# Three node stages of a graph network: inverse roots by Newton steps on VectorE, one group behind, and an ELU in another form

## What was changed

- The inverse root of a group is made on VectorE alone: a start value from the bits of `var` (shift right, subtract from a constant), three Newton steps of three instructions, and `nmr` at the end: 12 small instructions where there were 4, and ScalarE's Ln and Exp are gone. They run one group later, in pieces between the large instructions of the next group (`root_steps`), and so do the attention terms and the last sum (`attention_steps`, `out_steps`).
- `bend` comes one iteration later (group i-2 in iteration i), and TensorE's order follows; the loops have one more iteration.
- The ELU becomes exp(-relu(-z)) + max(z - 1, -1): ScalarE makes relu(-z), z - 1 and then exp of the negated relu (three instructions for two), and VectorE ends it with max(z - 1, -1) + e. No offset is left, so the matmul with -1, the copy of the weights that it needs, `less8` and the pass over x1 go.
- `ta_in` and `d0_in` are merged into `w_in`, so the waits on `w_in` wait for 29 transfers where they waited for 22. The zeros for clearing PSUM are bf16.

```diff
-        vcol = sb("vcol", [P, 8])
-        W4 = sb("W4", [P, 4 * P])
-        minus = sb("minus", [P, P])
-        less8 = sb("less8", [P, H2])
+        vcol = sb("vcol", [P, 15])
+        zero = sb("zero", [P, 512], BF16)
         inv = sb("inv", [P, NB, H])
         nmr = sb("nmr", [P, NB])
         var = sb("var", [P, NB])
...
-            act.wait_ge(S("ta_in"), 16 * 6)
+            act.wait_ge(S("w_in"), 16 * N_W_IN)
...
-                    blocks, n_ = slice(4 * g, min(4 * g + 4, NB)), k * NG + g
-                    act.wait_ge(S("var"), 3 + n_ + 1)
-                    act.activation(rstd[:, blocks], var[:, blocks], ACT.Ln).then_inc(S("std"), 1)
-                    act.wait_ge(S("std"), 3 + 2 * n_ + 1)
-                    act.activation(rstd[:, blocks], rstd[:, blocks], ACT.Exp, scale=-0.5).then_inc(S("std"), 1)
                     act.wait_ge(S("nmr"), k * NG + g + 1)
                     for b in range(4 * g, min(4 * g + 4, NB)):
                         a = act.activation(nodes[1][:, b, :], nodes[1][:, b, :], ACT.Identity, bias=nmr[:, b:b + 1], scale=rstd[:, b:b + 1])
@@ -714,8 +707,11 @@
                     else:
                         if (k - 1) * NG + g >= 2:
                             act.wait_ge(S("gT"), k * NG + g - 1)
-                        act.activation(expo[g % 2][:, 0:n], bank(g)[:, 0:n], ACT.Exp, bias=bias, scale=w)
-                        act.activation(fl(nodes[1])[:, 4 * g * P:4 * g * P + n], bank(g)[:, 0:n], ACT.Relu, bias=bias, scale=w).then_inc(S("bent"), 1)
+                        e = expo[g % 2][:, 0:n]
+                        act.activation(e, bank(g)[:, 0:n], ACT.Relu, bias=vcol[:, 10 + k:11 + k], scale=vcol[:, 7 + k:8 + k]).then_inc(S("below"), 1)
+                        act.activation(fl(nodes[1])[:, 4 * g * P:4 * g * P + n], bank(g)[:, 0:n], ACT.Identity, bias=vcol[:, 12 + k:13 + k], scale=w)
+                        act.wait_ge(S("below"), (k - 1) * NG + g + 1)
+                        act.activation(e, e, ACT.Exp, scale=-1.0).then_inc(S("bent"), 1)
...
-                    a = act.activation(bank(i)[:, 0:n], W4[:, 0:n], ACT.Copy, scale=0.0)
+                    a = act.activation(bank(i)[:, 0:n], zero[:, 0:n], ACT.Copy)
...
-                if l == 1:
-                    pe.matmul(bank(g)[:, 0:nb * P], minus[:, :], W4[:, 0:nb * P], start=True, stop=False, skip_group_check=True)
                 for j in range(nb):
                     b = 4 * g + j
-                    pe.matmul(bank(g)[:, j * P:(j + 1) * P], nodes[0][:, b, :], Wx[:, 0:P], start=(l == 0), stop=True, skip_group_check=True)
+                    pe.matmul(bank(g)[:, j * P:(j + 1) * P], nodes[0][:, b, :], Wx[:, 0:P], start=True, stop=True)
...
             def finish(k):
-                for g in range(NG + 1):
-                    if g < NG:
-                        if k == 0:
-                            if g == 0:
-                                y_group(0)
-                            if g + 1 < NG:
-                                y_group(g + 1)
+                if k == 0:
+                    y_group(0)
+                for i in range(NG + 2):
+                    if k == 0 and i + 1 < NG:
+                        y_group(i + 1)
+                    if k > 0 and i < NG:
+                        residual(k - 1, i)
+                    if i >= 2:
+                        if i == 2 and k < 2:
+                            pe.wait_ge(S("Wx"), k + 1)
+                        if k < 2:
+                            next_hw(k, i - 2)
                         else:
-                            residual(k - 1, g)
-                    if g > 0:
-                        if k < 2:
-                            if g == 1:
-                                pe.wait_ge(S("Wx"), k + 1)
-                            next_hw(k, g - 1)
-                        else:
-                            back(g - 1)
-                    if g < NG:
-                        normed_T(k, g)
+                            back(i - 2)
+                    if 1 <= i <= NG:
+                        normed_T(k, i - 1)
...
                 pe.wait_ge(S("res"), l + 1)
-                if l == 0:
-                    pe.wait_ge(S("Wx"), 2)
-                    pe.matmul(bank(7)[:, 0:H2], ones[:, :], Wx[:, P:P + H2], start=True, stop=True).then_inc(S("small"), 1)
...
+            def did(instruction):
+
+                c.did(instruction)
+                return c.n
+
+            def root_steps(k, g):
+
+                blocks = slice(4 * g, min(4 * g + 4, NB))
+                x, r, t = var[:, blocks], rstd[:, blocks], rsq[:, blocks]
+                m = did(v.tensor_scalar(t.bitcast(I32), x.bitcast(I32), 1, None, ALU.arith_shift_right))
+                yield
+                c.wait(m)
+                m = did(v.tensor_scalar(r.bitcast(I32), t.bitcast(I32), -1.0, 1597463007.0, ALU.mult, ALU.add))
+                yield
+                for _ in range(3):
+                    c.wait(m)
+                    m = did(v.tensor_tensor(t, r, r, ALU.mult))
+                    yield
+                    c.wait(m)
+                    m = did(v.scalar_tensor_tensor(t, t, -0.5, x, ALU.mult, ALU.mult))
+                    yield
+                    c.wait(m)
+                    m = did(v.scalar_tensor_tensor(r, t, 1.5, r, ALU.add, ALU.mult))
+                    yield
+                c.wait(m)
+                v.scalar_tensor_tensor(nmr[:, blocks], mv[:, blocks, 0], -1.0, r, ALU.mult, ALU.mult).then_inc(S("nmr"), 1)
+                yield
+
+            def nothing():
+                return iter(())
+
+            def run(steps, n=99):
+                for _ in range(n):
+                    next(steps, None)
+
             def finish(k):
 
                 l = k - 1
-                after = {}
-                for i in range(NG + 2):
-                    g, blocks = i, slice(4 * i, min(4 * i + 4, NB))
+                made = {}
+                for i in range(NG + 3):
+                    blocks = slice(4 * i, min(4 * i + 4, NB))
                     n = blocks.stop - blocks.start
-                    if g < NG:
+                    root = root_steps(k, i - 1) if 1 <= i <= NG else nothing()
+                    last = nothing()
+                    if i >= 3:
+                        last = attention_steps(k, i - 3) if k < 2 else out_steps(i - 3)
+                    if i == NG:
+                        run(root)
+                    if i < NG:
                         m = nodes[1][:, blocks, :]
-                        got = bank(g)[:, 0:n * P].rearrange("p (b f) -> p b f", f=P)
+                        got = bank(i)[:, 0:n * P].rearrange("p (b f) -> p b f", f=P)
+                        if 1 <= i:
+                            c.wait(made[i - 1])
                         if k == 0:
-                            v.wait_ge(S("y"), g + 1)
-                            c.did(v.tensor_tensor(m, got, bc(b2, 1, [P, n, P]), ALU.add))
+                            v.wait_ge(S("y"), i + 1)
+                            run(root, 1)
+                            m4 = did(v.tensor_tensor(m, got, bc(b2, 1, [P, n, P]), ALU.add))
+                            run(root, 2)
+                            run(last, 3)
                         else:
                             r = m.rearrange("p b (h c) -> p b h c", c=C)
                             share, loop = al[:, blocks, 0:H], al[:, blocks, H:H2]
-                            if g == 0:
+                            if i == 0:
                                 v.wait_ge(S("back_in"), 32 * k)
-                            v.wait_ge(S(f"al_in{AL_PART[g]}"), k * 16 * sum(AL_PART[b // 4] == AL_PART[g] for b in range(NB)))
-                            c.did(v.scalar_tensor_tensor(inv[:, blocks, :], share, 1e-16, loop, ALU.add, ALU.add))
-                            c.did(v.tensor_tensor(r, r, bc(loop, 3, [P, n, H, C]), ALU.mult))
-                            c.wait()
-                            c.did(v.reciprocal(inv[:, blocks, :], inv[:, blocks, :]))
-                            if g == 0:
+                            v.wait_ge(S(f"al_in{AL_PART[i]}"), k * 16 * sum(AL_PART[b // 4] == AL_PART[i] for b in range(NB)))
+                            m1 = did(v.scalar_tensor_tensor(inv[:, blocks, :], share, 1e-16, loop, ALU.add, ALU.add))
+                            run(root, 1)
+                            m2 = did(v.tensor_tensor(r, r, bc(loop, 3, [P, n, H, C]), ALU.mult))
+                            run(root, 1)
+                            c.wait(m1)
+                            m1 = did(v.reciprocal(inv[:, blocks, :], inv[:, blocks, :]))
+                            if i == 0:
                                 v.wait_ge(S("sum"), NSUP + 1 + k * PAIRS)
+                            c.wait(m2)
                             v.tensor_tensor(m, m, got, ALU.add).then_inc(S("summed"), 1)
-                    if k < 2 and i >= 2:
-                        attention(k, i - 2)
-                    if k == 2 and i >= 2:
```

(131 more changed lines are left out.)

## The program it belongs to

```python
def layer_norm(x, w, b, eps=1e-05):
    mu = x.mean(-1, keepdims=True)
    var = ((x - mu) ** 2).mean(-1, keepdims=True)
    return (x - mu) * jax.lax.rsqrt(var + eps) * w + b
...
h = h @ ip_w2 + ip_b2
h = jnp.clip(jax.nn.relu(layer_norm(h, pn_w, pn_b)), -10.0, 10.0)      # node stage 0
...
g = gat_conv(h, src, dst, tw, g1_w, ..., g1_b) + h
g = jax.nn.elu(layer_norm(jnp.clip(g, -10.0, 10.0), n1_w, n1_b))       # node stage 1
g2 = gat_conv(g, src, dst, tw, g2_w, ..., g2_b) + g
return jax.nn.elu(layer_norm(jnp.clip(g2, -10.0, 10.0), n2_w, n2_b))   # node stage 2
...
# inside gat_conv: h = x @ W; a_src = (h * att_src).sum(-1); a_dst = (h * att_dst).sum(-1)
x = x + (node stage 2)
```

## Where the time went without the edit

| | |
|---|---|
| time, median of 3 runs | 2255.33 us (2250.59 to 2256.99) |
| time of the profiled execution | 2253.38 us, its span 2251.6 us |
| mean granted TensorE clock in it | 0.809 |
| busy share of the span | PE 70%, DVE 65%, POOL 62%, PE weight load 52%, ACT 32% |
| chain that ended last, by engine | POOL 35%, PE 21%, issue 14%, DVE 12%, DMA 10%, ACT 7% |

### Its profile

One profiled execution on the slowest core, in us unless ns is written; L12 is line 12 of the kernel. 1 busy time (PEld: TensorE's weight loads), 2 busy tenths in 40 slices (PEclk: granted clock), 3 DMA queues, 4 the chain that ended last, 5 costly groups with the idle time before them and its releaser, 6 DMA issues.

```text
span 2251.6 us, 34978 instructions
## 1 busy us (share of the span) xinstructions
PE 1570.2 (70%) x10204; PEld 1160.3 (52%) x10205; DVE 1461.1 (65%) x3861; ACT 731.5 (32%) x1076; POOL 1389.6 (62%) x1449
## 2 busy tenths in 40 slices
PE   5989999899994587656650688865766505888653
PEld 2644444444442586555540577764555505777642
DVE  5825555454556885548978777755589887777555
ACT  2323333333331463467750100002667601000015
POOL 1057777777773140057777777777477777777770
PEclk9989999889996698775655899987566557999875
DMA  3876555555552684035552412221155625212111
GB/s 112 357 254 174 150 151 163 148 148 161 148 152 61 211 278 145 0 99 141 136 150 65 135 53 53 53 53 24 60 162 139 145 65 165 53 52 53 52 31 29
DMA packets 153056, 269.27 MB, mean 120 GB/s; under 512 B 30211, under 2 KB 97932, under 8 KB 144325
## 3 DMA queue, kind: packets, MB, share of 16 engines
q1 hardware_dynamic: 99500, 151.23, 21.2%
q0 software_dynamic: 51744, 112.80, 18.7%
q10 hardware_dynamic: 1722, 4.07, 0.8%
HBM read 191.17 MB, written 76.81 MB: 119 GB/s over the span
## 4 chain that ended last, share of the span: by engine, by line
POOL 35%; PE 21%; issue 14%; DVE 12%; DMA 10%; ACT 7%; SPq 1%; DVEq 0%; POOLq 0%; ACTq 0%
POOL ring L570 23%; POOL ring L515 11%; PE ps L950 5%; PE ps L965 4%; DMA src<-lo_d 4%; PE ps L850 2%; DMA ring<-kv_table,idx 2%; DMA v_spill<-ring 2%; DVE ring L1699 1%; ACT oh L740 1%; DMA ring<-v_spill 1%; PE ps L899 1%; PE ps L890 1%; ACT oh L742 1%; DVE node L1163 1%
## 5 line engine op out<-in xcount | busy, mean ns | idle before, releaser
L570 POOL DMA_INDIRECT ring<-row_table,idx x832 | 816.0, 981 | 253.6 <-issue 252.1
L950 PE MATMUL ps<-ring,wk 128*128 128x128 f32 x3328 | 455.0, 293 | 167.2 <-DVE wk L1710 160.1
L950 PEld LDWEIGHTS ps<-ring,wk 128*128 128x128 f32 x3328 | 416.7, 202 | 205.3 <-issue 204.3
L515 POOL DMA_INDIRECT ring<-kv_table,idx x416 | 407.1, 979 | 128.9 <-issue 125.0
L1710 DVE TENSOR_SCALAR wk<-iota,relbT 128x256 f32<-128x256 f32 x832 | 276.1, 378 | 162.1 <-PE ps L950 158.4
L1070 PE MATMUL ps<-A,oh 128*128 128x100 bf16 x2496 | 207.9, 270 | 129.8 <-ACT oh L742 115.0
L1070 PEld LDWEIGHTS ps<-A,oh 128*128 128x128 bf16 x2496 | 187.2, 134 | 150.2 <-issue 114.9
L1484 DVE COPY ring<-ps 8x512 f32<-8x512 f32 x103 | 69.9, 679 | 199.2 <-PE ps L869 199.2
L549 POOL DMA_INDIRECT starts_d<-nst,starti x50 | 50.6, 1011 | 189.2 <-DVE nst L1305 177.6
L770 ACT ACTIVATE ps<-weights 128x512 f32<-128x512 f32 (+1 forms) x8 | 4.1, 516 | 502.4 <-DVE ring L1699 502.4
L1632 DVE TENSOR_REDUCE weights<-wk 128x800 f32 (+1 forms) x104 | 164.1, 1578 | 0.1
(11 more groups left out here) (280 smaller groups left out, 2295.9 us busy)
## 6 DMA issues: line engine op xcount, KB each, us to landing
v_spill<-ring SPq DMA_DIRECT2D x26, 1024.0 KB
ring<-v_spill SPq DMA_DIRECT2D x26, 1024.0 KB
src<-lo_d SPq DMA_DIRECT2D x104, 256.0 KB
kv_table<-ring SPq DMA_DIRECT2D x16, 1024.0 KB, 3.9
ring<-row_table,idx POOLq DMA_INDIRECT x832, 2.5
kv_table<-node SPq DMA_DIRECT2D x8, 1024.0 KB, 4.3
ring<-kv_table,idx POOLq DMA_INDIRECT x440, 2.9
starts_d<-node SPq DMA_DIRECT2D x2, 1664.0 KB
```

Source lines behind the costliest of these rows:

```text
L515: pool.indirect_dma_start(kv_buf[h][:, j, :], None, kv_table, bass.IndirectOffsetOnAxis(ap=idx[:, h * SUP + j:h * SUP + j + 1], axis=0)).t ...
L570: pool.indirect_dma_start(rows[:, s, j, :], None, row_table[l], bass.IndirectOffsetOnAxis(ap=idx[:, s * SUP + j:s * SUP + j + 1], axis=0)) ...
L950: mm = pe.matmul(acc[:, ds(block * P + half * P, P)], onehot[:, half * P:(half + 1) * P], row, start=False, stop=True, skip_group_check=True)
```

## Forecast, written ahead of the run

The prediction took the three node stages as bound by the round through ScalarE and its table loads; -12, -4 and -5 us for stages 2, 1 and 0 sum to -21 us, 2234 us, 8 times in 10 between 2219 and 2246.

## Timing with the edit

The edit saved 1.6% of the run time.

The changed kernel takes 2217.76 us (median of 4, 2217.36 to 2223.03) for 2255.84 us before beside it, so the medians lie 38 us apart. The ratio of the two kernels is estimated as 0.9843, 95% interval 0.9826 to 0.9860; it is not the quotient of these two medians (0.9831), and by it the gain is 35 us. Measured once more the ratio was 0.9821 (0.9793 to 0.9849), 40 us. The profiled spans are 2251.6 and 2215.7 us, 35.9 us apart.

The account below looks back on a forecast made before the run.

Parts of the forecast that it names:

- the round through ScalarE: Three node stages: claimed bound by the round through ScalarE and its table loads, not by an engine's busy time.
- The loads of function tables: ScalarE in the three node stages: table loads named with the round as what bounds them; no separate size given.
- Stage 2: Third node stage: 3.45 us of waits less new work leaves about 8.4 us a group; -12 us over seven groups.
- the new work: VectorE, each group: eight added instructions of 0.16 us, put at 1.3 to 1.8 us a group.
- a shorter tail: End of the third node stage: claimed shorter, within that stage's -12 us; no size of its own.
- Stage 1: Second node stage: matmul with -1 (2.08 us a group) goes, but a TensorE round of about 9.6 us forms; -4 us.
- the product with the next layer's weights: TensorE, second node stage, low clock: about 4.5 us a group, four pairs of 0.77 us and four small products.
- Stage 0: First node stage: same TensorE round with less in it, TensorE busy 38 of 60 us; -5 us.
- The pass over x1, the zeros and the merged waits: First two lie beside longer work, the merged waits come late enough: nothing gained or lost.
- The rival: TensorE's order makes VectorE wait: first two node stages 8 us longer each, third gives 9: 2262 us; slower at 0.03.

## Afterwards

### Why the prediction was right in direction and cause, and too small in size

**The main cause.** The 38 us come from VectorE hardly waiting for ScalarE any more in the groups of the three node stages (layer norm and nonlinearity, 7 groups of nodes each), which nothing else covers. Before, VectorE's work on a group, the root on ScalarE, the normalization, the transpose, the nonlinearity and VectorE's last step of it followed one another, and VectorE waited 1.79 us for the root and 1.66 us for the ELU in each 10.19 us (stage 2). After, the root is made by VectorE between its instructions on the next group, and the nonlinearity is ended one group later; a group takes 7.53 us in stage 2. Neither half does it: with the roots on VectorE but in place the kernel took 2245.9 us (ratio to the kernel before 0.9972), with the late order and the new ELU but the roots on ScalarE 2260.6 us (1.0031). Both halves together, with the old ELU kept, took 2218.4 us (0.9847, interval 0.9826 to 0.9869), which within the interval is the whole gain. The late order with ScalarE's roots and the old ELU was not run; the third ScalarE instruction of the new ELU accounts for at most 8.7 us of the 2260.6 (0.62 us in 14 groups, an estimate).

**That the stages are bound by the round through ScalarE, not by busy time: right.** Their lengths fell by 35.2 of the 35.9 us between the two spans, while VectorE's busy time rose by 8 us. The loads of function tables that ScalarE makes ahead of Ln and of Exp, which the forecast named beside the round, were not the cost by themselves: with the root on VectorE at the same place they were gone, and a group got 0.2 us shorter.

**Stage 2, forecast at 8.4 us a group and -12 us: it gave 7.53 us and -14.4 us.** The mis-sized term is the new work, put at 1.3 to 1.8 us from rows of 0.16 us each: outside its waits VectorE spent 6.74 us on a group before and 6.97 us after, so it came to 0.2 us, and a new wait of 0.56 us for the residual, which the forecast did not have, took part of the rest. Between other instructions a small one costs about 0.1 us, an estimate: with the twelve of a root in one piece a group takes 9.1 us with 0.97 us of waiting, spread it takes 7.53 with 0.56, so 1.2 us less outside the waits, and the piece is 12 x 0.195 = 2.34 us long; some 1.2 us for twelve is left. The same forecast had a shorter tail, which is wrong: from the last `var` to the end it went from 5.8 to 9.1 us (from the last `nmr`, 3.2 to 6.8), the price of the later order.

**Stage 1, forecast as a round through TensorE of 9.6 us and -4 us: the round is there, but 8.3 us long, and the stage gave -8.1 us.** The term that failed is the product with the next layer's weights, put at about 4.5 us by adding durations (four pairs of 0.77 us are 3.08, and the rows of the small products, 0.43 us each, come on top). These rows overlap: the pairs start 0.86 us apart, and four take 3.43 us. That is 1.1 of the 1.3 us. In one group the clock was at its higher level (granted 0.97), and then the group took 7.53 us as in stage 2.

**Stage 0, forecast at -5 us: it gave -12.7 us, more than half of the whole miss (7.7 of 14.2 us).** It was put down as the same round with less in it, without adding up its rows. Its waits were as large as in the other stages (1.79 us for the root, about 2 us for the ReLU) in a group of only 7.9 us, and TensorE, at 38 of 60 us busy, did not hold the groups up afterwards: they took 5.7 to 6.0 us with the pairs of the product at 0.47 us and at 0.77 us alike. VectorE still waits 0.7 to 1.3 us for the ReLU in a group, as nine of the root's twelve steps come behind it: with the twelve in one piece ahead of it that wait was gone and a group took 4.5 to 5.6 us. Some of the 12.7 us is luck: 1.5 us lie ahead of the first `var`, and a second profile of the same kernel has a gain of 11.1 us, without them.

**The pass over x1, the zeros and the merged waits, forecast at nothing:** no stage or phase shows a cost; all that lies outside the stages came out 0.7 us shorter, but as it differs by 4.5 us between two profiles of the same kernel, a cost of a few us would not show. The matmul with -1 was off the path in the order of before (removing it with the ELU's new form made stage 1 3.0 us longer) and is on it in the new order (with it stage 1 is 73.0 us long instead of 65.7).

**The sum:** forecast -21 us and 2234 us (2219 to 2246); measured -38 us and 2217.8 us, 1.2 us below the low end; by the ratio, 0.9826 to 0.9860, the time is 2217 to 2224 us, so the low end is as far as the measurement can tell. The rival, that TensorE's new order would make VectorE wait in stages 0 and 1 and lengthen each by 8 us, has its mechanism in stage 1 (1.25 us a group) but not its size.

### What to carry to other kernels

Where two engines hand one group of data back and forth, look for the round and add its waits; moving a step to the waiting engine, or making it later, may each be worth little or nothing where both together remove the wait (0.9972 and, with the new ELU, 1.0031 here; 0.9847 together). A row of small dependent steps is best spread between large instructions of other data: it cost 2.34 us in one piece and about 1.2 us spread. Where the round still sets the pace, as in stage 0, put them ahead of the instruction that waits (4.5 to 5.6 us a group for 5.7 to 6.2). When sizing a round, take distances between starts and not sums of durations, and count the tail that one more iteration of lateness adds (3.3 to 5.5 us a stage here).

### What was not expected of the hardware

- Small VectorE instructions of 128x4 are 0.16 us long in the rows and 0.195 us apart when each waits for the one before, but take about 0.1 us between independent ones, as estimated above. The Trainium skill, Perfetto Trace Analysis, section "Optimizing Scalar/DVE Operations", says of the overhead of an instruction that its profiled latency is about twice the time for which the engine is busy, as the half for the write acknowledgement overlaps with the next instruction. The trace agrees: 0.16 us in the row, 0.07 to 0.09 us from start to start.
- With the late order and the roots on ScalarE, the activation after a table load of 1.28 us starts 1.30 us after the load did (2219.36 to 2220.66 us), and the load starts 0.02 us after the activation before it has ended (2217.82 to 2217.84): nothing more is lost by the change of table.
